# Placement of projections, value turns, products and bank copies in the attention steps of a two-call macaron kernel

### Which function is being tuned?

```python
x = x + 0.5 * ffn0(layernorm(x))      # FP6-quantised linear
x = x + attn0(layernorm(x))           # causal attention
x = x + 0.5 * ffn0(layernorm(x))
x = x + 0.5 * ffn1(layernorm(x))
x = x + mamba(layernorm(x))
x = x + 0.5 * ffn1(layernorm(x))

def ffn1(x):
    q, k = einsum('btc,hdc->bhtd', x, Wq), einsum('btc,hdc->bhtd', x, Wk)
    w, sel = top_k(einsum('btc,hec->bthe', x, Ws), 2)
    mix_v = einsum('bthk,bthke->bthe', sigmoid(w), one_hot(sel))
    v = einsum('bthe,bted->bhtd', mix_v, einsum('btc,edc->bted', x, Wv))
    probs = softmax(einsum('bhid,bhjd->bhij', q * DH ** -0.5, k))
    attn = einsum('bhij,bhjd->bihd', probs, v)
    mask_o = one_hot(top_k(einsum('btc,hec->bthe', x, Wd), 2)).sum(3)
    return einsum('bthe,bthd,efd->bthf', mask_o, attn, Wo).sum(2)
```

### Which lines change?

Steps of pieces are moved: `pk` of pairs 3 to 7 four steps earlier than `pq` of the same pair, `vturn` from pair 2 on two steps later, the products from the sixth on two, four or five steps earlier, the last denominators and everything in the end of the job (END) three or four steps earlier. Pieces of five kinds at odd steps from 9 to 67 of a job are copied out at step g + 2, in `due`, instead of g + 1; in both steps the copies come behind that step's exponential or maximum. Since `pk` no longer follows `pq`, the semaphore counts of the rounded halves come from a table, and the first scores of a pair wait for the projection that comes later.

```diff
@@ -133,7 +133,7 @@
                     return UNITS * i + g - SLOT[i]
             return -1
 
-        END = UNITS + 9
+        END = UNITS + 6
         PIECES = {
             "front": [(18, "f_z", 0), (20, "f_lin", 0), (21, "f_z", 1), (22, "f_lin", 1)]
             + [(25 + h, "f_norm", h) for h in range(2)] + [(27 + h, "f_key", h) for h in range(2)]
@@ -144,21 +144,21 @@
             + [(56, "f_z", 2), (58, "f_lin", 2), (59, "f_z", 3), (60, "f_lin", 3)],
             "job": [(-14, "norm", 0), (-13, "norm", 1), (-12, "gate", 0), (4, "gate", 1)]
             + [((-10, 2)[p] if p < 2 else 8 * p - 5, "pq", p) for p in range(PAIRS)]
-            + [((-9, 2)[p] if p < 2 else 8 * p - 5, "pk", p) for p in range(PAIRS)]
+            + [((-9, 2, 11)[p] if p < 3 else 8 * p - 9, "pk", p) for p in range(PAIRS)]
             + [((-6, -5, -4, -3)[c], "value", c) for c in range(NVAL)] + [(1, "value_turn", c) for c in range(4)]
             + [(2, "mix_turn", 0)]
             + [((5, 5, 5, 5, 7, 7, 7, 7)[c], "vmix", c) for c in range(NMIX)]
-            + [((8, 13, 17, 25, 33, 41, 49, 57)[p], "vturn", p) for p in range(PAIRS)]
-            + [(4 * a + (9 if a < 5 else 11 if a < 10 else 13), "att", a) for a in range(HALF)]
-            + [(8 * p + 15, "den_turn", p) for p in range(PAIRS - 1)] + [(UNITS + 6, "den_turn", PAIRS - 1)]
-            + [(UNITS + 7, "den_rows", 0)]
+            + [((8, 13)[p] if p < 2 else 8 * p + 3, "vturn", p) for p in range(PAIRS)]
+            + [(4 * a + 9 if a < HALF - 3 else (63, 65, 68)[a - HALF + 3], "att", a) for a in range(HALF)]
+            + [(8 * p + 15, "den_turn", p) for p in range(PAIRS - 1)] + [(UNITS + 2, "den_turn", PAIRS - 1)]
+            + [(UNITS + 3, "den_rows", 0)]
             + [(END + (0, 1, 1, 2, 3, 4, 5, 6)[c], "att_turn", c) for c in range(8)]
             + [(END + (2, 4, 6, 8)[c], "omix", c) for c in range(J)]
             + [(END + (4, 6, 8, 9)[j], "out_rows", j) for j in range(J)],
             "mamba": [(-1, "m_norm", 0), (6, "m_norm", 1)] + [((7, 8, 9, 12)[c], "m_xz", c) for c in range(2 * HALVES)]
             + [(14, "m_dbl", 0)] + [(17 + c, "m_dt", c) for c in range(HALVES)] + [(25, "m_out", 0), (27, "m_out", 1)],
         }
-        IN_STEP = {"vmix": 0, "vturn": 1, "att": 2, "mix_turn": 3.2, "pq": 3.4, "pk": 3.5, "att_turn": 4, "omix": 5, "out_rows": 6}
+        IN_STEP = {"vmix": 0, "vturn": 1, "att": 2, "den_turn": 2.5, "mix_turn": 3.2, "pq": 3.4, "pk": 3.5, "att_turn": 4, "omix": 5, "out_rows": 6}
         AT = {(what, c): u for pieces in PIECES.values() for u, what, c in pieces}
         order = sorted(((BASE[kind, n] + u, what, c, n) for kind, n in BASE for u, what, c in PIECES[kind]),
                        key=lambda piece: (piece[0], IN_STEP.get(piece[1], 3), piece[1:]))
@@ -171,6 +171,7 @@
 
 
         full, taken, at_step, n_taken, bank_of, before, in_bank = {}, {}, {}, [0, 0], [], [], {}
+        rounded, late = {}, set()
         SPARE = {"job": (EB, EB + 1), "lead": (EB, EB + 1, TB, TB + 1), "post": (1, 2, 3, 4, 5, EB, EB + 1),
                  "mamba": (EB, EB + 1, 1), "front": (1, 2, 3, 4, 5, EB, EB + 1)}
         n_in = dict.fromkeys(SPARE, 0)
@@ -179,6 +180,10 @@
             full[what, c, n] = k + 1
             taken[what, c, n] = n_taken[by_dve(what, c)]
             at_step.setdefault(g, []).append((k, what, c, n))
+            if what in ("pq", "pk"):
+                rounded[what, c, n] = len(rounded) + 1
+            if what in ("att", "vturn", "den_turn", "pq", "pk") and 8 < g - SLOT[n] < UNITS + 4 and (g - SLOT[n]) % 2 == 1:
+                late.add(k)
             ring = {"m_": "mamba", "f_": "front", "w_": "front"}.get(what[:2], "job")
             if ring == "job":
                 ring = "lead" if g < SLOT[n] else "post" if what in AFTER_UNITS else "job"
@@ -186,6 +191,11 @@
             n_in[ring] += 1
             before.append(in_bank.get(bank_of[k]))
             in_bank[bank_of[k]] = (what, c, n)
+
+        def due(g):
+
+            return [piece for piece in at_step.get(g - 2, ()) if piece[0] in late] + \
+                   [piece for piece in at_step.get(g - 1, ()) if piece[0] not in late]
 
         def wait_full(eng, what, c, n):
 
@@ -574,7 +584,7 @@
 
                     i, p, j = w // (J * PAIRS), w // J % PAIRS, w % J
                     if j == 0:
-                        wait_taken(pe, "pk", p, i)
+                        wait_taken(pe, "pk" if p < 3 else "pq", p, i)
                     if w >= 2:
                         pe.wait_ge(sem("prob"), 2 * w - 2)
                     for k, (l, r) in enumerate(((0, 0), (1, 0), (0, 1))):
@@ -981,7 +991,7 @@
                     takes_first = unit(g) >= 0 and unit(g) % UNITS <= 4
                     if unit(g - 2) >= 0 and not takes_first:
                         softmax(unit(g - 2))
-                    for k, what, c, n in at_step.get(g - 1, ()):
+                    for k, what, c, n in due(g):
                         if what in ("pq", "pk"):
                             round_qk(k, what, c, n)
                         elif what == "m_dbl":
@@ -1037,7 +1047,7 @@
                                                            op0=ALU.mult, op1=ALU.add)
                     elif what in ("pq", "pk"):
                         a = 0 if what == "pq" else 1
-                        dve.wait_ge(sem("qk_hi"), 2 * (PAIRS * n + c) + a + 1)
+                        dve.wait_ge(sem("qk_hi"), rounded[what, c, n])
                         ins = dve.tensor_tensor(qk[:, c % 2, a, 1, :], bank, qk[:, c % 2, a, 0, :].bitcast(F32),
                                                 ALU.subtract)
                     elif what == "vmix":
```

### What does the profiler show before the change?

How to read it: one execution, slowest core, us unless ns; L and a number is a source line. 1 busy time by engine, 2 the same in 40 slices (tenths; PEclk the granted TensorE clock), 3 DMA queues, 4 the chain that set the end, 5 groups by cost and what they waited for, 6 DMA issues and landing times.

```text
span 443.0 us, 9243 instructions; the slowest of 8 cores (438.9 to 443.0 us)
## 1 busy us (share of the span) xinstructions
PE 374.4 (85%) x3573; PEld 236.1 (53%) x3573; DVE 308.5 (70%) x534; ACT 256.4 (58%) x573; POOL 83.3 (19%) x105
## 2 busy tenths in 40 slices
PE   2779786999988998897888888775799989999897
PEld 0357453566655565694322222353566655666577
DVE  5948688466797676343799999768556877767432
ACT  1244166678877888412646555046568877888621
POOL 3211200000000950001056665100000000490000
PEclk9989895999999999997959999999699999999999
DMA  5400000300000000000000000000110000000000
GB/s 140 117 0 2 1 2 0 49 2 1 2 1 1 1 2 1 1 3 0 1 0 1 1 0 0 0 4 0 36 15 2 1 1 1 2 1 1 2 1 27
DMA packets 17339, 4.74 MB, mean 11 GB/s; under 512 B 11472, under 2 KB 17168, under 8 KB 17296
## 3 DMA queue, kind: packets, MB, share of 16 engines
q1 hardware_dynamic: 15296, 3.43, 3.8%
q10 hardware_dynamic: 2000, 0.72, 0.7%
HBM read 3.37 MB, written 0.79 MB: 9 GB/s over the span
## 4 chain that ended last, share of the span: by engine, by line
PE 50%; DVE 26%; issue 12%; ACT 8%; POOL 1%; DMA 1%; DVEq 0%; SPq 0%; ACTq 0%; POOLq 0%
PE ps L610 12%; PE ps L582 7%; DVE arena L1185 7%; DVE nmax L1019 5%; PE ps L597 5%; PE ps L624 4%; PE ps L709 3%; PE ps L682 3%; ACT prob L849 2%; PE ps L620 2%; PE ps L570 2%; DVE qk L1041 2%; ACT qk L962 2%; PE ps L815 2%; DVE arena L1271 1%
## 5 line engine op out<-in xcount | busy, mean ns | idle before, releaser
L1019 DVE TENSOR_REDUCE nmax<-ps 128x2 f32<-128x1024 f32 x64 | 78.1, 1220 | 33.6 <-PE ps L582 33.2
L849 ACT ACTIVATE prob<-ps,nmax 128x512 f32<-128x512 f32 x128 | 86.9, 680 | 23.9 <-DVE nmax L1019 23.7
L487 POOL TENSOR_TENSOR arena<-chosen_o,token_of 128x512 f32<-128x512 f32 x32 | 32.9, 1068 | 189.3 <-DVE chosen_o L1095 189.3
L582 PE MATMUL ps<-qk 64*128 64x512 f32 x384 | 62.4, 429 | 5.5 <-ACT prob L849 5.4
L610 PE MATMUL ps<-probT,v_sb 128*64 128x256 f32 x512 | 62.3, 385 | 0.5
L597 PEld LDWEIGHTS ps<-ident,prob 64*128 64x128 f32 x1024 | 40.8, 140 | 27.0 <-issue 22.4
L597 PE MATMUL ps<-ident,prob 64*128 64x64 f32 x1024 | 44.4, 227 | 11.6 <-DVE probT L231 7.1
L231 DVE COPY probT<-ps 128x512 f32<-128x512 f32 x64 | 43.6, 682 | 8.4 <-PE ps L597 8.4
L582 PEld LDWEIGHTS ps<-qk 64*128 64x128 f32 x384 | 31.8, 186 | 26.2 <-issue 16.4
L815 PE MATMUL ps<-arena,ident 128*128 128x512 f32 x64 | 37.0, 670 | 9.7 <-DVE arena L1193 9.7
L610 PEld LDWEIGHTS ps<-probT,v_sb 128*64 128x64 f32 x512 | 34.3, 136 | 17.2 <-issue 1.5
(11 more groups left out here) (201 smaller groups left out, 537.4 us busy)
## 6 DMA issues: line engine op xcount, KB each, us to landing
region_c<-in_L_ffn_Wq_dram SPq DMA_DIRECT2D x1, 512.0 KB, 13.3
region_c<-in_L_ffn_Wk_dram SPq DMA_DIRECT2D x1, 512.0 KB, 14.4
gates_d<-gate_o SPq DMA_DIRECT2D x2, 256.0 KB, 2.3
chosen_o<-gates_d SPq DMA_DIRECT2D x2, 256.0 KB, 5.2
x_main<-in_L_attn_x_dram SPq DMA_DIRECT2D x2, 128.0 KB, 3.7
region_c<-in_L_ffn_Wv_dram ACTq DMA_DIRECT2D x1, 256.0 KB, 7.2
region_c<-in_L_ffn_Wo_dram ACTq DMA_DIRECT2D x1, 256.0 KB, 12.1
w_in<-in_L_attn_W_in_dram SPq DMA_DIRECT2D x1, 256.0 KB, 10.5
```

The source lines that it names most:

```text
L487: pool.tensor_tensor(diag_o[:, b * GB:(b + 1) * GB, o], per_token.rearrange("p g (t e) -> p g t e", t=1).broadcast_to([P, GB, TM, E]), tok ...
L582: ins = pe.matmul(ps[:, SB + 2 * w % 4 + o, :], qk[o * DH:(o + 1) * DH, p % 2, 0, l, j * P:(j + 1) * P], qk[o * DH:(o + 1) * DH, p % 2, 1, ...
L849: act.activation(prob[:, v % NB, :], ps[:, SB + v % 4, :], ACT.Exp, bias=nmax[:, p, j, o:o + 1], accum_out=den[:, p, j, o:o + 1]).then_inc ...
L1019: dve.tensor_reduce(nmax[:, p, j, :], ps[:, SB + 2 * w % 4:SB + 2 * w % 4 + 2, :], X, ALU.max, negate=True).then_inc(sem("row_max"), 1)
```

### How fast was the old version?

| | before |
|---|---|
| median of 3 runs | 446.82 us (445.1 to 447.8) |
| the profiled execution | 444.75 us, span 443.0 us on the slowest core |
| PE busy | 374.4 us (85%) |
| DVE busy | 308.5 us (70%) |
| ACT busy | 256.4 us (58%) |
| POOL busy | 83.3 us (19%) |
| chain that ended last | PE 50%, DVE 26%, issue 12%, ACT 8% |

### What happened to the run time?

Run time went down by 2.5%.

The changed kernel takes 435.32 us (433.44 to 436.55, 4 runs) where the kernel before takes 447.24 us (445.1 to 447.8, 4 runs, timed together): ratio 0.9747, 95% interval 0.972 to 0.9775, 11.9 us less. The forecast was 439 us with 432 to 446.

What follows compares the result with a forecast made beforehand. TensorE was taken to set the pace in the score, exponential and product stages; 6.5 us of their idle time and 1.5 us at the ends gave 446.8 - 8 = about 439 us, range 432 to 446.

Steps and rivals of the forecast that it cites:

- TensorE sets the pace: Score, exponential and product stage of both gated-attention calls: TensorE bounds it; spreading work wins its idle time, 15.5 us in all.
- why TensorE ran dry: Middle pairs: both projections fall into a product's step, next blocks have only scores and turns; 8.04 us busy between 360 and 370.
- a loop of at least 3.6 us: Per block, from scores to free banks: 0.98 us scores, 1.22 maximum, two exponentials of 0.68; two blocks in flight.
- the stages' term: Both score, exponential and product stages: half of TensorE's idle time (7.3 and 6.1 us) is won, 6.5 us.
- the ends: Ends of the stages, where the denominators come earlier: 1.5 us won.
- The way to the other side: Copies two steps later hold two spare banks: some 14 TensorE waits of 0.7 us, about 449 us; chance of slower 0.09.

### Why was the prediction right, and where its sizes were off?

**The main cause.** The gain comes from the new steps of the side work (projections, value turns, products, denominators: the "pieces"), not from the later time at which their banks are copied out. With the new steps and the old time of the copies the kernel took 434.4 us, ratio 0.9752 (0.9682 to 0.9822) against 0.9747 for the whole change; with the later copies on the old steps it took 461.5 us. In the profiled executions, 8.7 us apart, the two stages of scores, exponentials and products went from 110.8 and 110.1 us to 105.8 and 105.6 us, 9.5 us together (medians of the cores). The new steps work only as a whole: with the key projections alone put back beside the query projections the kernel took 444.8 us, with products and end of the job put back 459.2 us (all copies at their old time in both), against about 447 us before the change.

**Right: TensorE sets the pace, and evening out its work frees it.** That was the step that carried the forecast. TensorE is now busy for 46.64 of 48.30 us over four pairs, where it was for 49.95 of 54.60 us.

**Right in the main: why TensorE ran dry.** The prediction said that two projections and a product meet in one step, that the next blocks have nothing beside scores and turns, and that they then wait out a loop of at least 3.6 us from scores over maximum and exponentials to free banks. TensorE's longest waits in the middle pairs do follow blocks without a piece. But the three meet for only two of the eight pairs of a job, and the larger wait was not at the end of that loop. TensorE's wait for the exponentials was 5.4 us and went to 2.7; the one ahead of the turns of the probabilities was 11.6 us and went to 1.1. In the stretch of the kernel before at 359 to 363 us VectorE waits for ScalarE's rounding of both projections, subtracts, takes a maximum, and only then makes the copy behind which TensorE's turns start 1.65 us late. The Trainium skill says of this in "PSUM — Partial Sum Buffer", section "Engine vs sequencer instructions", that the queues of ScalarE, VectorE and GpSimd are strictly first in, first out. The trace agrees: with products and end put back, VectorE stood up to 4.3 us at one subtraction with a maximum and that copy behind it.

**What that wait depends on.** Not on VectorE's idle time alone. VectorE's idle time ahead of the subtractions was 15.9 us before the change; with the new steps and the old time of the copies it was 25.6 us, and with the key projections also put back 19.3 us. Yet TensorE's wait ahead of the turns was 4.9 and 2.6 us there, against 11.6, 17.8 and 19.7 us in the three kernels with the products at their old steps. At the new steps a product stands in every other block and gives TensorE work in the meantime. With the key projections put back (444.8 us) the gain was lost to another wait, 8.4 us: a value turn and two projections in one step are three pieces for two banks, and the third waits for the first to be copied out.

**Too small: the stages' term, 6.5 us forecast, 9.5 us measured.** It was half of TensorE's idle time (7.3 and 6.1 us, of which the half is 6.7) in stretches that left out the first pairs. That idle time did halve: from the ninth maximum of a job on it fell from 5.9 to 2.6 us in each, 6.6 us together. In the first pairs it rose by about 2 us in both jobs together (5.8 and 6.4 us, now 7.1 each); with the copies at their old time it is 5.6 and 5.4 us there. Between first and last maximum that makes 4.6 us. The other 4.9 us came off the busy time, a term that the prediction did not have: it fell from 99.1 to 96.1 us and from 97.8 to 95.9 us. On core 2 in job 1 the groups' own busy times add up to 107.0 us before and 106.4 us after, and most of the difference is eight of 472 turns that now fall behind the last maximum. The time in which any matmul ran is 99.13 and 96.15 us, so more of each group's first matmul now lies under the last of the group before: 7.9 us of overlap before, 10.2 after. The Trainium skill, "TensorE: Matmul & The Clock Gate", section "Step-by-step: what each phase is for", says that the drain of one matmul overlaps the fill of the next in a back-to-back stream; the 0.71 us of 16 turns after a gap and 0.65 us without one fit that. No experiment was made on it, and the profile models the ends of matmuls, so how the 9.5 us divide into idle and busy time rests on that model. The 9.5 us themselves do not, as they are read between two maxima of VectorE.

**Too small: the ends, 1.5 us forecast, 2.7 us measured** (12.6 us from last maximum to first mixing, now 11.3 in both jobs). With the copies at their old time it is 10.7 us: the later copies cost 0.6 us at each end.

**Missing: a loss of 2.5 us between the jobs.** The end of the job moved three steps up, the first half of the Mamba layer's norm did not, so it came to stand behind the last output block on VectorE instead of between two of them. The stretch from last mixing to first scan went from 25.0 to 27.5 us. With that norm three steps earlier it is 25.0 us again, and the kernel takes 432.2 us.

**The total.** Two terms were too small by 4.2 us together and a loss of 2.5 us had no term. So 8 us were forecast where the parts measured in the profiled executions make 9.7 us. That these errors cancel in part is luck.

**The way to the other side: a real mechanism, small here.** The prediction's strongest counter-case was that pieces held longer on two spare banks would cost about 10 us, 14 waits of 0.7 us. In the changed kernel TensorE does wait for banks that are copied out later: ten times 0.3 us ahead of a product and twice 1.4 us ahead of a value turn, 5.8 us in all. With the copies at their old time it has none of these waits. Waits ahead of the turns and for the exponentials are shorter by as much, and the whole costs nothing that can be measured (435.3 against 434.4 us; ratios 0.9747 and 0.9752). From step 9 on no step of the changed kernel has more than two pieces. In placements that have steps with three the later copies cost far more than forecast: 461.5 us on the old placement, 3.4% above before, and 467.6 against 444.8 us with the key projections put back. The later copies gain nothing in any of the three placements tried with and without them.

**What stays open.** The last of the table's differences, 1.7 us from last scan to job 2's first maximum, is within what the cores of one kernel differ by (23.7 to 26.2 us), and was not followed up. The share of the value turns' move was not tried by itself, nor that of the end of the job, which was put back together with the products. With the key projections put back, the value turn stood in their step; so no run has the meeting of two projections as its only difference, and what it costs without a third piece is not known. Five steps of a job have three pieces both with the key projections put back (444.8 us) and with the products put back (459.2 us); the waits differ (8.4 us for a bank in the one, 19.7 us ahead of the turns in the other), but what makes the second so much longer was not tried further.

### What carries over to other kernels?

When side work is spread over a software pipeline, count per step both TensorE's time and the pieces against the spare banks: every step should have its share and none more pieces than banks. Moving one part of a set alone can make a kernel slower (projections and value turns without the products: 459.2 us, from about 447) though the whole set makes it faster (434.4 us). In-order engines carry the pile-up on: look at what stands behind a waiting instruction in the engine's list, not only at how long it waits; and when the end of a stage is moved up, move the first work of the next stage with it (2.5 us here).

### What did the runs show of the hardware that was not expected?

VectorE's idle time says little by itself: ahead of the projections' subtraction it was 15.9 us in the kernel before, 0 in the changed one and 25.6 us in one that is as fast as the changed one (ratios 0.9747 and 0.9752). TensorE's busy time in the units' stages is no constant of the work: 99.1 us before and 96.1 us after for job 1, at a mean granted clock of 0.95 of full speed in both (core 2). The profile models the ends of matmuls, so this is as good as that model; the stage itself became 5.0 us shorter while idle time fell by 1.9 us.
